# Keys by four wide products with transposes behind, own PSUM banks for the last sums, and a new order around the end of attention

## The chip, the cores and the metric

The kernel runs on the 8 cores of one Trainium2 chip. Each core gets 512 of the 4,096 tokens and runs the same program, with no exchange between cores. The metric is the device time in microseconds (us) of the slowest core. Five engines work side by side, each through its own queue in order: TensorE (PE in the profile), VectorE (DVE), ScalarE (ACT), GpSimd (POOL) and SyncE (SP), which issues the DMAs. Two granted TensorE clocks are possible, 1.2 and 2.4 GHz; the profile gives the granted clock as a share of full speed. Engines wait for each other through semaphores: `wait_ge(s, n)` holds an engine's queue until semaphore `s` has been raised `n` times.

## The reference

One layer of cross attention and a quantised linear layer, with residuals around both:

```python
x = x + attention(layernorm(x), ctx, ctx, mask, W_Q, W_K, W_V, W_O)   # 16 heads of 32, 128 keys
x = x + linear(layernorm(x), weight, bias)
# linear: x and weight are quantised in blocks of 32 to a 6-bit grid with a scale per block,
#         multiplied back by their scales, then x_d @ weight_d.T + bias
```

`x` is 2 x 2048 x 512, the context 2 x 128 x 512, all weights 512 x 512, all fp32.

## The kernel before

A core holds its 512 tokens as 4 tiles of 128 rows (index `i`), and the 512 features as 4 chunks of 128 (index `c` or `k`; a chunk is 4 heads). Everything is in SBUF; PSUM has 8 banks of 512 fp32 columns (`scores0`, `scores1` hold two each, then `bank4` to `bank7`). Most products run as three products of rounded parts (`_hi`, `_lo`), where the low part is what rounding left over; so each operand is written once by ScalarE (`hi`) and once by VectorE or GpSimd (`lo`).

The order of the work on each engine is written out by hand; nothing schedules it. The stages:

1. **Start.** SyncE loads the token tiles, the context and the weights. VectorE makes the layer norm of each tile (`x_stats`, `x_variance`, GpSimd's `rstd`, then `x_norm`), TensorE transposes it (`xT`), ScalarE and VectorE write `xnT_hi` and `xnT_lo`. TensorE also makes the keys, transposed, in 16 products of 128 columns (L924), in `bank_k` (bank 5); ScalarE copies them to `k2` (semaphore `k_hi`), VectorE writes the low part (`k_lo`) and then a row of constants up to `pick_max`. GpSimd spreads `k2` into `k_diag`.
2. **Queries and maxima.** Four chunks of queries, 12 products each (`first_queries` L942, `queries` L952). Behind each chunk, `maxima` (L970) multiplies the queries with `k_diag`, one product for each tile; VectorE reduces each to `row_max` (L705). Three banks take turns, so `maxima` number `n` waits for row maximum `n - 2`. Between them VectorE writes the low part of the queries (`queries_lo`) and, in `w_scales`, the block scales of the four row tiles of the linear layer's weight. `max_rows` transposes the maxima and ScalarE negates them.
3. **Attention by chunks.** `scores(c)`, ScalarE's `exps(c)`, `sum_up(c)` (sums of the exponentials, `bank_sum`), `weigh(c)` (`bank_pv`). VectorE's `reciprocals(c)` (L748 reciprocal, L750 `rec_hi`, L752 `rec_rows`, L758 `rec_wide`; for chunk 2 GpSimd writes `rec_wide`), then TensorE's `spread_reciprocals(c)` (L1045, `bank_ex`), then VectorE's `divide(c)` (L765), and `attnT` in two parts. Beside it `wf_rows(i)` transposes the dequantised weight rows, into `bank_wfT`, and `wf_hi_part`, `wf_lo_part` copy them out.
4. **Output projection.** `project(i, chunks)`, three products for each chunk (L878), into `bank_wo` (banks 0 to 3).
5. **Linear layer.** For each tile VectorE adds the residual (`residual`, L790), takes statistics (`x1_stats`, `x1_variance`) and block scales (`x_amax`, `x_scl`, `x_rscl`); ScalarE centres and rounds to the grid; GpSimd divides by the scales (`x_over`), takes `rstd` (`x_deviation`), and multiplies back (`x_times`, L397); TensorE transposes (`xdT_rows`) and multiplies (`feed_forward`, L1100); GpSimd adds the bias (`add_bias`, L459); VectorE adds the product (`output`, L823) and SyncE stores.

`keep_warm(n, bank)` issues `n` products whose result nobody reads.

Of the kernel before, what the change touches and what calls it, by code (L numbers as in the profile page):

```python
# [12 lines left out]
ALU = mybir.AluOpType  # L13
# [19 lines left out]
def attention_ffn(nc, x, ctx, mask, w_q, w_k, w_v, w_o, w_f, bias, out):  # L33
# [29 lines left out]
    with ExitStack() as es:  # L63
# [38 lines left out]
        ctxT = sb("ctxT", [P, KC, P])  # L102
        k2 = sb("k2", [P, 2, KC, P], F32R)
# [47 lines left out]
        bank_mask_col = bank[6]  # L151
        bank_warm = bank[7]
        bank_pv = bank[4]
        bank_wfT = bank[5]
        bank_ex = bank[6]
        bank_sum = bank[7]
# [38 lines left out]
        wk_in = [sem(f"wk_in{i}") for i in range(2)]  # L195
# [31 lines left out]
        k_full = sem("k_full")  # L227
        k_hi = sem("k_hi")
# [65 lines left out]
        def _(sp):  # L294
# [3 lines left out]
            def load_keys(h):  # L298
                sp.dma_start(wk_raw[:, :, half(h)], by_k(w_k)[:, :, half(h)]).then_inc(wk_in[h], 16)
# [7 lines left out]
            load_keys(1)  # L307
            for p in range(2):
                sp.dma_start(wq_raw[:, two(p), half(0)], by_k(w_q)[:, two(p), half(0)]).then_inc(wq_in[p], 16)
# [12 lines left out]
        def _(pool):  # L322
# [152 lines left out]
            x_rescale(3)  # L475
            add_bias(0)
            x_times(3)
# [5 lines left out]
        def _(act):  # L483
# [56 lines left out]
            def wf_hi_part(i):  # L540
                act.wait_ge(deqT_full, i + 1)
                copy(wf[0][:, :, col(i)], by_chunk(bank_wfT), wf_hi)
# [10 lines left out]
            round_to_grid(1)  # L553
            wo_high(0)
            queries_hi(3)
            for c in range(1, KC):
                wo_high(c)
# [5 lines left out]
            weighed_values(0)  # L563
            round_to_grid(2)
            wf_hi_part(0)
            round_to_grid(3)
            exps(2)
            weighed_values(1)
            wf_hi_part(1)
            def attn_high(c):  # L570
# [9 lines left out]
            wf_hi_part(2)  # L580
# [13 lines left out]
            centre(0)  # L594
            centre(1)
            wf_hi_part(3)
            round_to_grid(TILES)
# [11 lines left out]
        def _(dve):  # L609
# [49 lines left out]
            x_variance(2)  # L659

# [9 lines left out]
            x_norm(2)  # L670
            x_stats(3)
            x_variance(3)
            xnT_lo_part(1)
            x_norm(3)
# [5 lines left out]
            lo(k2[:, 1], by_chunk(bank_k), k2[:, 0], k_lo)  # L680
# [49 lines left out]
            def wf_lo_part(i):  # L730
                dve.wait_ge(wf_hi, i + 1)
                lo(wf[1][:, :, col(i)], by_chunk(bank_wfT), wf[0][:, :, col(i)], wf_lo)
# [3 lines left out]
            for c in range(1, KC):  # L736
# [5 lines left out]
                w_scales(c)  # L742
            for i in range(TILES):
                row_maxima(3, i)

            def reciprocals(c):
                dve.wait_ge(sum_full, c + 1)
                nc.vector.reciprocal(rec[:, c, :], bank_sum[:, 0:P]).then_inc(rec_ready, 1)  # L748
                dve.wait_ge(rec_ready, c + 1)
                nc.vector.tensor_copy(rec_hi[:, c, :], rec[:, c, :]).then_inc(rec_hi_ready, 1)  # L750
# [11 lines left out]
            def divide(c):  # L762
                dve.wait_ge(ex_full, c + 1)
                dve.wait_ge(pv_ready, c + 1)
                nc.vector.tensor_tensor(attn[:, c, :], attn[:, c, :], bank_ex, ALU.mult).then_inc(attn_ready, 1)  # L765
# [10 lines left out]
            wf_lo_part(0)  # L776
            reciprocals(1)
# [57 lines left out]
            x1_stats(0)  # L835
            x1_variance(0)
            x_amax(1)
# [9 lines left out]
            x_rscl(2)  # L847
            residual(3)
# [3 lines left out]
            x_lo(0)  # L852
# [5 lines left out]
            x_lo(1)  # L858
            output(0)
            x_lo(2)  # L860
            output(1)
            x_lo(3)
# [5 lines left out]
        def _(pe):  # L868
# [44 lines left out]
            last.then_inc(ctxT_full, 1)  # L913
            keep_warm(1, bank_warm)
            xT(0)
            keep_warm(2, bank_warm)
            xT(1)
            pe.wait_ge(ctxT_ready, 1)
# [278 lines left out]
```

## Time and profile before

| | us |
|---|---|
| median of 3 runs | 87.07 (86.27 to 87.59) |
| the profiled execution's own time | 86.06 |
| its span on the slowest core | 84.4 |
| spans of the 8 cores | 83.3 to 84.4 |
| busy on that core: PE, DVE, POOL, ACT | 76.5, 63.2, 45.7, 37.6 |
| granted clock of the 8 cores | 0.996 to 1.000 |

The span is the time from the first to the last instruction of the slowest core; the execution's own time is 1.66 us longer. Times in the rows below are from the start of the span. A busy TensorE need not be the bound: its products overlap, and the chain of waits says which engine ends last at each place.

### The profile page before, as it was taken

To read this page: it belongs to the slowest core of one execution; us is meant where nothing else is said; L and a number is where in the kernel's file an instruction comes from. 1 tells how busy PE (TensorE), PEld (TensorE's weight loads), DVE (VectorE), ACT (ScalarE), POOL (GpSimd) and SP (SyncE) were. 2 spreads that over 40 slices of the span, in tenths; PEclk is the share of its full clock that TensorE was granted. 3 is DMA by queue.
4 is the path that set the end of the run, shared out by engine and by line. 5 is a ranking of instruction groups with operands and counts; after the bars stand their busy time and mean duration, and the time that the engine had idled before them with its cause. 6 is when DMAs were issued, how large, how long until landed. Compare 5 with 4: busy or idle time off the path is not lost.

```text
span 84.4 us, 1436 instructions; the slowest of 8 cores (83.3 to 84.4 us)
## 1 busy us (share of the span) xinstructions
PE 76.5 (91%) x521; PEld 53.0 (63%) x521; DVE 63.2 (75%) x138; ACT 37.6 (45%) x58; POOL 45.7 (54%) x65
## 2 busy tenths in 40 slices
PE   2899957999999998999999997999999989999970
PEld 1457656988676883547373743456888766787760
DVE  2458959698999995995756989953799999706840
ACT  3301322772024149756998785242255366051100
POOL 6502402059993609998054057341017978999920
PEclk9999999999999999999999999999999999999999
DMA  0999989899896100000000000000000000001252
GB/s 9 253 185 261 306 236 355 252 337 318 271 356 70 35 0 0 0 0 0 0 8 0 0 0 8 0 0 0 0 0 4 4 8 0 0 0 73 103 224 98
DMA packets 5305, 7.96 MB, mean 94 GB/s; under 512 B 306, under 2 KB 2610, under 8 KB 5298
## 3 DMA queue, kind: packets, MB, share of 16 engines
q1 hardware_dynamic: 5296, 7.87, 32.7%
q8 instruction: 4, 0.07, 0.3%
q14 instruction: 3, 0.02, 0.1%
q10 hardware_dynamic: 2, 0.00, 0.0%
HBM read 6.82 MB, written 1.05 MB: 93 GB/s over the span
## 4 chain that ended last, share of the span: by engine, by line
PE 52%; DMA 11%; POOL 9%; ACT 8%; DVE 7%; issue 5%; SPq 2%; POOLq 2%; DVEq 0%
DMA x<-in_x 11%; PE scores L878 10%; PE scores L952 9%; PE scores L1001 4%; PE bank L970 4%; PE bank L871 4%; PE scores L942 3%; PE bank L986 3%; POOL xnT_lo L430 3%; PE scores L1100 3%; PE bank L1100 3%; ACT wv_raw L537 3%; PE bank L1032 2%; POOL x L459 2%; PE bank L924 2%
## 5 line engine op out<-in xcount | busy, mean ns | idle before, releaser
L705 DVE TENSOR_REDUCE row_max<-bank 128x4 f32<-128x512 f32 x16 | 9.9, 668 | 0.0
L348 POOL TENSOR_TENSOR rstd<-veps,mhalf 128x1 f32<-128x1 f32 x8 | 4.4, 552 | 8.4 <-DVE veps L620 8.4
L970 PE MATMUL bank<-k_diag,q 128*128 128x512 f32 x16 | 7.7, 490 | 0.0
L397 POOL TENSOR_TENSOR wf_raw<-grid,scl 128x512 f32<-128x512 fp8e4 x4 | 4.2, 1049 | 6.4 <-ACT grid L505 6.4
L386 POOL TENSOR_TENSOR ratio<-wq_raw,rscl 128x512 f32<-128x512 f32 x4 | 4.2, 1052 | 5.7 <-DVE rscl L722 5.7
L430 POOL TENSOR_TENSOR xnT_lo<-xn,xnT_hi 128x512 fp32r<-128x512 f32 x3 | 3.9, 1284 | 6.1 <-DVE xnT_hi L769 3.2
L878 PE MATMUL scores<-wo_hi,xnT_hi 128*128 128x512 f32 x16 | 6.7, 420 | 0.2 <-issue 0.2
L878 PE MATMUL scores<-wo_hi,xnT_lo 128*128 128x512 f32 x16 | 6.3, 394 | 0.0
L878 PE MATMUL scores<-wo_lo,xnT_hi 128*128 128x512 f32 x16 | 6.3, 394 | 0.0
L360 POOL TENSOR_TENSOR k_diag<-k,head_rows 128x512 fp32r<-128x512 f32 x4 | 4.2, 1054 | 3.9 <-ACT k L485 3.9
L885 PE MATMUL bank<-warm_tile 128*128 128x512 bf16 x9 | 4.7, 619 | 1.5 <-DVE warm_tile L634 1.5
L1100 PE MATMUL bank<-wf_hi,k_diag 128*128 128x512 f32 x16 | 5.5, 413 | 0.4 <-ACT k_diag L485 0.3
L1100 PE MATMUL scores<-wf_hi,k_diag 128*128 128x256 f32 (+1 forms) x24 | 5.8, 328 | 0.1
L505 ACT ACTIVATE grid<-ratio 128x512 fp8e4<-128x512 f32 x8 | 5.0, 624 | 1.9 <-POOL ratio L386 1.9
L748 DVE RECIPROCAL ctx_sb<-bank 128x128 f32<-128x128 f32 x4 | 3.8, 958 | 2.0 <-PE bank L1032 2.0
L485 ACT ACTIVATE k_diag<-bank 128x512 fp32r<-128x512 f32 x4 | 2.4, 598 | 6.5 <-PE bank L871 6.5
L459 POOL TENSOR_TENSOR x<-x,bias_rows 128x512 f32<-128x512 f32 x4 | 5.1, 1293 | 0.0
L403 POOL TENSOR_TENSOR wo_lo<-wo_raw,wo_hi 128x512 fp32r<-128x512 f32 x4 | 5.0, 1279 | 0.0
L924 PE MATMUL bank<-ctxT,wk_raw 128*128 128x128 f32 x32 | 4.1, 277 | 0.9 <-DMA wk_raw<-in_L_xattn_W_K 0.9
L397 POOL TENSOR_TENSOR wv_raw<-grid,dscl 128x512 f32<-128x512 fp8e4 x4 | 4.2, 1049 | 1.3 <-ACT grid L505 1.3
L386 POOL TENSOR_TENSOR ratio<-wf_raw,rscl 128x512 f32<-128x512 f32 x4 | 4.2, 1049 | 1.3 <-DVE rscl L722 1.3
L537 ACT ACTIVATE wv_raw<-scores,mask_bias 128x1024 f32<-128x1024 f32 x4 | 4.2, 1110 | 1.3 <-PE scores L1004 1.3
(131 smaller groups left out, 203.6 us busy)
## 6 DMA issues: line engine op xcount, KB each, us to landing
x<-in_x SPq DMA_DIRECT2D x4, 256.0 KB, 5.5
wk_raw<-in_L_xattn_W_K SPq DMA_DIRECT2D x2, 512.0 KB, 9.4
wf_raw<-in_L_ffn_weight SPq DMA_DIRECT2D x1, 1024.0 KB, 12.4
wv_raw<-in_L_xattn_W_V SPq DMA_DIRECT2D x1, 1024.0 KB, 12.1
wo_raw<-in_L_xattn_W_O SPq DMA_DIRECT2D x1, 1024.0 KB, 14.3
out_x<-x SPq DMA_DIRECT2D x3, 256.0 KB, 2.0
wq_raw<-in_L_xattn_W_Q SPq DMA_DIRECT2D x2, 256.0 KB, 9.7
wq_raw<-in_L_xattn_W_Q SPq DMA_DIRECT2D x1, 512.0 KB, 10.0
```

Of the source, the lines that this page charges most:

```text
L386: nc.gpsimd.tensor_tensor(blocks(ratio[:, m % 2, :]), blocks(src), per_block(rscl[:, m, :]), ALU.mult).then_inc(ratio_ready, 1)
L397: nc.gpsimd.tensor_tensor(blocks(dequantised(m)), blocks(grid[:, m % 2, :]), per_block(scl[:, m, :] if m < TILES else dscl[:, m - TILES, : ...
L403: nc.gpsimd.tensor_tensor(wo[1][:, c, :], wo_raw[:, c, :], wo[0][:, c, :].bitcast(F32), ALU.subtract).then_inc(wo_lo, 1)
L430: nc.gpsimd.tensor_tensor(attnT[1][:, c, :], attn[:, c, :], attnT[0][:, c, :].bitcast(F32), ALU.subtract).then_inc(attnT_lo[0], 1)
L459: nc.gpsimd.tensor_tensor(x1[:, i, :], x1[:, i, :], bias_rows[:], ALU.add).then_inc(bias_added, 1)
L537: nc.scalar.activation(probs_by_chunk[c % 2][:, 2 * two:2 * two + 2, :], bank_st[two][:], ACT.Exp, bias=mask_bias[:], scale=SCALE).then_in ...
L705: nc.vector.tensor_reduce(row_max[:, i, c // 2, c % 2:P:DH], bank_mx[n % 3].rearrange("p (h k) -> p h k", k=P), AX_X, ALU.max).then_inc(mx ...
L878: done = nc.tensor.matmul(dst, lhs(a, k), rhs(c, k), start=first and n == 0, stop=last and n == len(terms) - 1)
L924: last = nc.tensor.matmul(bank_k[:, col(c)], wk_raw[:, k, col(c)], ctxT[:, k, :], start=k == 0, stop=k == KC - 1)
L952: last = nc.tensor.matmul(bank_q[c % 2], wq[a][:, k, col(c)], xnT[b][:, k, :], start=k == 0 and n == 0, stop=k == KC - 1 and n == 2)
L970: nc.tensor.matmul(bank_mx[n % 3], q2[:, 0, c, col(i)], k_diag[:, c, :, :].rearrange("p h k -> p (h k)"), start=True, stop=True).then_inc( ...
L1100: done = nc.tensor.matmul(ff[:, columns], xdT[part][i % 2][:, k, :], wf[c][:, k, columns], start=part == 0 and k == 0 and c == 0, stop=par ...
```

## The change

- **Keys.** The key weight comes in four DMAs of 128 rows rather than two of 256 columns. `keys(k)` multiplies the context with one of these blocks of rows, 512 columns wide, and the four add up in `bank_k`. So the keys come out with keys as rows; ScalarE copies them (`k_rows`), and TensorE transposes them in four pieces into bank 6 (`bank_kT`), in the middle of the first chunk of queries. `k2` and its low part are read from there. `maxima` no longer waits for `k_lo`, `max_rows(0)` does.
- **Start on VectorE.** `x_stats(3)` stands before `x_norm(2)`; `x_norm(3)` before `xnT_lo_part(1)`.
- **Scales of the weight.** `w_scales` 1, 2 and 3 stand later on VectorE. On ScalarE one `round_to_grid` stands behind `queries_hi(3)`, two others later.
- **Banks.** The last `sum_up` has bank 2, the last `spread_reciprocals` bank 3, the last `wf_rows` bank 7; so the last sums and the last spread wait for nothing that read the old banks.
- **`rec_hi`** is the maximum of a tile with itself (tensor_tensor) rather than a copy.
- **End of attention.** The first chunks of `project` 0, 1 and 2 are spread between the last steps; `wf_rows(2)` stands behind the whole of `project(0)`; `xdT_rows(0)` in the middle of `project(3)`.
- **Linear layer.** `residual(0)` stands before `wf_lo_part(2)`, `x1_stats(0)` before `x_amax(0)`, `x_lo(0)` before `residual(3)`, `x_times(3)` before `add_bias(0)`. Three `keep_warm` products go.

```diff
-            for c in range(KC):
-                if c in (1, 2):
-                    xT(c + 1)
-                pe.wait_ge(wk_in[c // 2], 16)
-                for k in range(KC):
-                    last = nc.tensor.matmul(bank_k[:, col(c)], wk_raw[:, k, col(c)], ctxT[:, k, :], start=k == 0,
-                                            stop=k == KC - 1)
+            def keys(k):
+                if k == 0:
+                    pe.wait_ge(ctxT_ready, 1)
+                pe.wait_ge(wk_in[k], 16)
+                return nc.tensor.matmul(bank_k, ctxT[:, k, :], wk_raw[:, k, :], start=k == 0, stop=k == KC - 1)
...
+            def key_rows():
+                pe.wait_ge(k_rows_ready, 1)
+                transpose_chunks(bank_kT, k_rows[:]).then_inc(kT_full, 1)
...
+            act.wait_ge(k_full, 1)
+            copy(k_rows[:], bank_k, k_rows_ready)
             wq_part(1)
-            act.wait_ge(k_full, 1)
-            copy(k2[:, 0], by_chunk(bank_k), k_hi)
+            act.wait_ge(kT_full, 1)
+            copy(k2[:, 0], by_chunk(bank_kT), k_hi)
...
-            xnT_lo_part(0)
-            x_norm(2)
-            x_stats(3)
-            x_variance(3)
+            x_stats(3)
+            x_norm(2)
+            x_variance(3)
...
+            xnT_lo_part(0)
+            x_norm(3)
...
-                w_scales(c)
+                if c == 2:
+                    w_scales(1)
             for i in range(TILES):
                 row_maxima(3, i)
+            w_scales(2)
...
-                nc.vector.tensor_copy(rec_hi[:, c, :], rec[:, c, :]).then_inc(rec_hi_ready, 1)
+                nc.vector.tensor_tensor(rec_hi[:, c, :], rec[:, c, :], rec[:, c, :], ALU.max).then_inc(rec_hi_ready, 1)
...
             reciprocals(0)
             wf_lo_part(0)
+            w_scales(3)
...
-            wf_lo_part(2)
             residual(0)
             x1_mean(0)
-            residual(1)
-            x1_mean(1)
+            x1_stats(0)
             x_amax(0)
             x_scl(0)
             x_rscl(0)
-            x1_stats(0)
+            residual(1)
+            x1_mean(1)
             x1_variance(0)
+            wf_lo_part(2)
...
-            project(0, range(2))
+            project(1, range(0, 1))
+            project(0, range(1, 2))
             spread_reciprocals(3)
-            project(1, range(2))
+            project(1, range(1, 2))
+            project(2, range(0, 1))
             project(0, range(2, 3))
+            project(0, range(3, KC))
             wf_rows(2)
-            project(0, range(3, KC))
             project(1, range(2, KC))
-            project(2, range(KC))
+            project(2, range(1, KC))
             wf_rows(TILES - 1)
-            project(3, range(KC))
+            project(3, range(2))
             xdT_rows(0)
-            keep_warm(2, bank[0])
+            project(3, range(2, KC))
             feed_forward(0, 0)
```

TensorE around the keys, before (`scores<-ident,xn` is a transpose of a tile, `wq_hi` the first chunk of queries):

```order
L924 MATMUL bank<-ctxT,wk_raw 128x128 x4
L871 MATMUL scores<-ident,xn 128x128 x4
L924 MATMUL bank<-ctxT,wk_raw 128x128 x4
L871 MATMUL scores<-ident,xn 128x128 x4
L924 MATMUL bank<-ctxT,wk_raw 128x128 x8
L942 MATMUL scores<-xnT_hi,wq_hi 128x512 x4
```

and with the change:

```order
L929 MATMUL bank<-wk_raw,ctxT 128x512
L882 MATMUL scores<-ident,xn 128x128 x4
L929 MATMUL bank<-wk_raw,ctxT 128x512
L882 MATMUL scores<-ident,xn 128x128 x4
L929 MATMUL bank<-wk_raw,ctxT 128x512 x2
L960 MATMUL scores<-xnT_hi,wq_hi 128x512 x2
L960 MATMUL scores<-xnT_lo,wq_hi 128x512 x2
L960 MATMUL scores<-xnT_hi,wq_lo 128x512 x2
L882 MATMUL bank<-ident,k_rows 128x128 x4
L960 MATMUL scores<-xnT_hi,wq_hi 128x512 x2
```

Behind the last transposed tile stand two wide products in place of eight narrow ones, and the transposed keys now come behind six products of queries.

VectorE in the stage of maxima, before, from the second chunk's queries (the `amax`, `scl`, `rscl` rows are `w_scales`):

```order
L611 TENSOR_TENSOR q2<-scores1,q2 128x512
L705 TENSOR_REDUCE row_max<-bank7 128x4
L705 TENSOR_REDUCE row_max<-bank4 128x4
L710 TENSOR_REDUCE amax<-wf_raw 128x16
L716 TENSOR_SCALAR scl<-amax 128x16
L722 RECIPROCAL rscl<-scl 128x16
L705 TENSOR_REDUCE row_max<-bank5 128x4
```

and with the change, same place:

```order
L619 TENSOR_TENSOR q2<-scores1,q2 128x512
L713 TENSOR_REDUCE row_max<-bank7 128x4
L713 TENSOR_REDUCE row_max<-bank4 128x4
L713 TENSOR_REDUCE row_max<-bank5 128x4
L713 TENSOR_REDUCE row_max<-bank7 128x4
L619 TENSOR_TENSOR q2<-scores1,q2 128x512
L713 TENSOR_REDUCE row_max<-bank4 128x4
L713 TENSOR_REDUCE row_max<-bank5 128x4
L718 TENSOR_REDUCE amax<-wf_raw 128x16
```

The second tile's scales move behind four more row maxima.

VectorE at the start of the linear layer, before (the first row is `wf_lo_part(2)`, the second `residual(0)`):

```order
L611 TENSOR_TENSOR wf_lo<-bank,wf_hi 128x4x128
L790 SCALAR_TENSOR_TENSOR x,row_sum<-scores,x 128x512
L795 TENSOR_SCALAR nmean<-row_sum 128x1
L790 SCALAR_TENSOR_TENSOR x,row_sum<-scores,x 128x512
L795 TENSOR_SCALAR nmean<-row_sum 128x1
L710 TENSOR_REDUCE amax<-wq_raw 128x16
```

and with the change:

```order
L801 SCALAR_TENSOR_TENSOR x,row_sum<-scores,x 128x512
L806 TENSOR_SCALAR nmean<-row_sum 128x1
L811 BN_STATS stats<-x 128x6
L718 TENSOR_REDUCE amax<-wq_raw 128x16
L724 TENSOR_SCALAR scl<-amax 128x16
L730 RECIPROCAL rscl<-scl 128x16
L801 SCALAR_TENSOR_TENSOR x,row_sum<-scores,x 128x512
L806 TENSOR_SCALAR nmean<-row_sum 128x1
L623 BN_AGGR mv<-stats 128x2
L628 TENSOR_SCALAR veps<-mv 128x1
L619 TENSOR_TENSOR wf_lo<-bank,wf_hi 128x4x128
```

`wf_lo_part(2)` now stands ten instructions behind `residual(0)`.

## Rows read from the trace of the kernel before

**Rows 1.** The page's chain that ended last, shares of the span by engine.
```profile
PE 52%; DMA 11%; POOL 9%; ACT 8%; DVE 7%; issue 5%; SPq 2%; POOLq 2%; DVEq 0%
```

**Rows 2.** Chain in order of time, the start: start us, us, what.
```profile
3.12 9.02 DMA x<-in_x
...
13.93 0.56 DVE xn L631
...
14.53 0.66 PE scores L871 x4
15.19 1.79 PE bank L924 x16
16.97 2.81 PE scores L942 x12
```

**Rows 3.** Timeline, keys to first maxima: start us, us, engine, instruction, [idle before, releaser].
```profile
11.62 1.13 PE L924 MATMUL bank<-ctxT,wk_raw 128*128 128x128 f32 x8 [0.93 <-DMA wk_raw<-in_L_xattn_W_K]
...
17.01 0.60 ACT L485 ACTIVATE k<-bank 128x512 fp32r<-128x512 f32 x1 [0.15 <-PE bank L924]
...
21.05 1.30 POOL L355 TENSOR_TENSOR wq_lo<-wq_raw,wq_hi 128x512 fp32r<-128x512 f32 x1
...
21.77 0.61 DVE L716 TENSOR_SCALAR scl<-amax 128x16 f32<-128x16 f32 x1
...
22.58 1.22 DVE L705 TENSOR_REDUCE row_max<-bank 128x4 f32<-128x512 f32 x2
...
23.26 0.19 PEld L970 LDWEIGHTS bank<-k_diag,q 128*128 128x128 f32 x1 [0.42 <-DVE row_max L705]
```

**Rows 4.** Chain in order of time, end of the maxima to the first scores.
```profile
27.29 0.50 PE bank L970
...
31.20 0.52 ACT grid L505
...
33.55 0.97 PE scores L1001 x11
...
36.03 0.86 PE bank L986 x2
```

**Rows 5.** Timeline, end of attention, VectorE and GpSimd.
```profile
49.13 0.96 DVE L748 RECIPROCAL ctx_sb<-bank 128x128 f32<-128x128 f32 x1 [0.17 <-PE bank L1032]
...
50.12 0.23 DVE L750 CAST rec_hi<-ctx_sb 128x128 fp32r<-128x128 f32 x1
...
50.39 0.35 DVE L752 SCALAR_TENSOR_TENSOR rec_rows<-rec_hi,neg_low,ctx_sb 128x128 f32<-128x128 f32 x1
...
52.20 1.27 POOL L430 TENSOR_TENSOR xnT_lo<-xn,xnT_hi 128x512 fp32r<-128x512 f32 x1 [0.34 <-ACT xnT_hi L485]
...
52.42 1.13 DVE L750 CAST rec_hi<-ctx_sb 128x128 fp32r<-128x128 f32 x1
...
54.58 0.68 DVE L765 TENSOR_TENSOR xn<-xn,bank 128x512 f32<-128x512 f32 x1
...
56.01 1.30 POOL L430 TENSOR_TENSOR xnT_lo<-xn,xnT_hi 128x512 fp32r<-128x512 f32 x1 [2.53 <-ACT xnT_hi L485]
```

**Rows 6.** Chain in order of time, the output projection.
```profile
58.33 0.44 PE bank L871 x4
58.77 4.90 PE scores L878 x21
```

**Rows 7.** Timeline, the linear layer: residual, GpSimd's last products, last outputs.
```profile
59.43 0.69 DVE L611 TENSOR_TENSOR wf_lo<-bank,wf_hi 128x512 fp32r<-128x512 f32 x1 [1.44 <-ACT wf_hi L485]
...
60.04 0.68 DVE L790 SCALAR_TENSOR_TENSOR x<-scores,x 128x512 f32<-128x512 f32 x1
...
71.82 1.05 POOL L397 TENSOR_TENSOR wv_raw<-grid,dscl 128x512 f32<-128x512 fp8e4 x1 [0.40 <-ACT grid L505]
...
80.77 0.42 DVE L823 TENSOR_TENSOR x<-scores,x 128x256 f32<-128x256 f32 x1 [0.55 <-POOL x L459]
...
81.82 0.42 DVE L823 TENSOR_TENSOR x<-scores,x 128x256 f32<-128x256 f32 x1 [0.62 <-PE scores L1100]
```

More of the change, by code:

```diff
@@ L194, in attention_ffn @@
         ctx_in = sem("ctx_in")
-        wk_in = [sem(f"wk_in{i}") for i in range(2)]
+        wk_in = [sem(f"wk_in{i}") for i in range(KC)]
         wv_in = sem("wv_in")
@@ L475, in _ @@
             x_rescale(3)
+            x_times(3)
             add_bias(0)
-            x_times(3)
             add_bias(1)
@@ L563, in _ @@
             weighed_values(0)
+            wf_hi_part(0)
             round_to_grid(2)
[L565 to L566 removed]
             exps(2)
@@ L569, in _ @@
             wf_hi_part(1)
+            round_to_grid(3)
             def attn_high(c):
@@ L847, in _ @@
             x_rscl(2)
+            x_lo(0)
             residual(3)
@@ L858, in _ @@
             x_lo(1)
+            x_lo(2)
             output(0)
-            x_lo(2)
+            x_lo(3)
             output(1)
-            x_lo(3)
             output(2)
@@ L926, in _ @@
-            last.then_inc(k_full, 1)
-            def first_queries():
-                for part, (a, b) in enumerate(((0, 0), (1, 0), (0, 1))):
-                    for k in range(KC):
-                        if part == 0:
-                            if k == 0:
-                                pe.wait_ge(xnT_hi, TILES)
-                                pe.wait_ge(xnT_lo, TILES - 1)
-                            if k in (0, 2):
-                                pe.wait_ge(wq_hi, k // 2 + 1)
-                        if part == 1 and k in (0, 2):
-                            pe.wait_ge(wq_lo[0], k // 2 + 1)
-                        if part == 2 and k == 0:
+            keys(0)
@@ new lines, in _, with first_queries @@
+            xT(2)
+            keys(1)
+            xT(3)
+            keys(2)
+            last = keys(3)
+            last.then_inc(k_full, 1)
+            def key_rows():
+                pe.wait_ge(k_rows_ready, 1)
+                transpose_chunks(bank_kT, k_rows[:]).then_inc(kT_full, 1)
+            def first_queries(h):
+                for a, b in ((0, 0), (0, 1), (1, 0)):
+                    for k in (2 * h, 2 * h + 1):
+                        if k == 0 and (a, b) == (0, 0):
+                            pe.wait_ge(xnT_hi, TILES)
+                            pe.wait_ge(xnT_lo, TILES - 1)
+                        if k == 0 and (a, b) == (0, 1):
@@ L941, in first_queries @@
                             pe.wait_ge(xnT_lo, TILES)
+                        if k == 2 * h and (a, b) == (0, 0):
+                            pe.wait_ge(wq_hi, h + 1)
+                        if k == 2 * h and (a, b) == (1, 0):
+                            pe.wait_ge(wq_lo[0], h + 1)
                         last = nc.tensor.matmul(bank_q[0], wq[a][:, k, col(0)], xnT[b][:, k, :],
-                                                start=part == 0 and k == 0, stop=part == 2 and k == KC - 1)
-                last.then_inc(q_full, 1)
+                                                start=k == 0 and (a, b) == (0, 0),
+                                                stop=k == KC - 1 and (a, b) == (1, 0))
@@ L946, in queries @@
+                if h == 1:
+                    last.then_inc(q_full, 1)
             def queries(c, k):
@@ L976, in max_rows @@
                 pe.wait_ge(mx_ready, 2 * TILES * (g + 1))
+                if g == 0:
+                    pe.wait_ge(k_lo, 1)
                 for i in range(TILES):
@@ L1135, in _ @@
                 sum_up(c)
+                if c == KC - 1:
+                    project(0, range(0, 1))
                 spread_reciprocals(c - 1)
```

68 lines of the change are left out of this document (39 added, 29 removed).

## The prediction

> **What bounds the kernel now.** I read the chain that ended last first. TensorE holds 52% of it, and the rest goes in small shares to every other engine [rows 1]: the engines pass the work around, and a saving counts only where its engine stands on the chain. Then I read the chain in order of time at the three places that the change touches. At the start it is the last token tile: its DMA lands at 3.12 + 9.02 = 12.14, VectorE's norm of it starts at 13.93, the transposes at 14.53, then the last eight key products (16 passes, 1.79) end at 16.97 and the queries follow without a gap [rows 2]. In the maxima TensorE and VectorE are nearly level: the row maxima start at 22.58, and TensorE's next load waits 0.42 for the first [rows 3]. At the end of attention the chain runs through VectorE's reciprocals and GpSimd's low part, which ends at 56.01 + 1.30 = 57.31 [rows 5]. In the linear layer VectorE starts at 60.04 [rows 7]. GpSimd is the bound near its end: from 71.82 it runs one `x_times`, one `x_over`, the last scales, the last `x_times` and four `add_bias` without a break, and what comes out at 80.77 waits for it; only the last half tile, 81.82, waits for TensorE [rows 7].
>
> **The start, worked out.** In the new DMA order the last tile is behind 256 KB of key weight instead of 512 KB, so it takes the place that the end of the first half of that weight had. The product that waited for that half began at 11.62 [rows 3]. So the tile lands about 0.52 earlier. But `x_stats(3)` now stands before `x_norm(2)`, and the 0.56 of that norm (the duration of the row at 13.93 [rows 2]) falls between the statistics and the variance of tile 3. The two cancel: `xT(3)` starts near 14.57 instead of 14.53 and lasts 0.66. Behind it are two wide products. The value products have the same form and take 0.86 each on the chain [rows 4]. So the queries start at 14.57 + 0.66 + 1.72 = 16.95 against 16.97: no gain. Ends: 0.5 worse if the tile does not land earlier, 0.5 better if it gains a whole microsecond. What stands behind the new wait of `x_stats(3)` on VectorE is `x_norm(2)` and with it `xT(2)`, which TensorE has time for.
>
> **The keys come later.** Six of the twelve query products are half of 2.81, 1.40 [rows 2]. The four transposes take 0.44 (a transposed weight tile [rows 6]). The copy of the rows (0.60, as the `k` copy [rows 3]) is hidden by the six products, and the next weight copy on ScalarE stands behind it with time to spare. Then the copy to `k2` starts at about 16.95 + 1.40 + 0.44 + 0.04 = 18.83, against 17.01 [rows 3]: `k_hi` is 1.82 later. VectorE's low keys, its constants, the first queries' low part, and GpSimd's `k_diag` all hang on it, so the first row maximum, 22.58 [rows 3], moves by about the same. TensorE is only about 0.3 later up to there (+0.44 for the transposes, less the 0.02 and what the wide products save), so it now stands still some 1.8 at the fourth `maxima`, where it stood 0.42.
>
> **What of that is won back before the first scores.** The stall further on, a 0.50 at 27.29 where a product takes 0.23 in a row, goes, since VectorE has lost one `w_scales` before it: 0.27 [rows 4]. `queries_hi(3)` no longer stands behind a `round_to_grid`, 0.52 [rows 4]. So the first scores, 33.55 [rows 4], start 1.82 - 0.27 - 0.52, about 1.0 later. From there to the sums of chunk 2 the chain is TensorE and the exps, with no product changed. `w_scales` 2 and 3 stand in VectorE's waits there. I carry the 1.0.
>
> **End of attention.** `reciprocals(2)`, 49.13 [rows 5], comes 1.1 later, 0.1 of it from `w_scales(3)`. Each `rec_hi` costs more: a two-input operation of this size takes 0.35, the copy 0.23 [rows 5], so +0.13 on the chain for chunk 2. For chunk 3 the copy took 1.13, because it was held until GpSimd's operation of 52.20 to 53.47 ended [rows 5]; if the maximum is not held, it saves 0.77. So the division that ended at 54.58 + 0.68 = 55.26 [rows 5] ends 1.1 + 0.13 - 0.77 = 0.46 later. TensorE fills the wait with a chunk of `project(1)` and one of `project(2)`, 0.70 each (three of the 21 products in 4.90 [rows 6]). `wf_rows(2)`, 0.44, no longer stands before the end of `project(0)`. That end was 58.77 + 0.70 = 59.47 [rows 6] and becomes 59.47 + 0.46 - 0.44, some 59.5, or 59.2 where TensorE has no restart to pay; I take 59.4. The own banks of the last sums and spread free the spread from the division of chunk 2; but it is still behind `project(0)` on TensorE, so they cost and give nothing by themselves.
>
> **Linear layer.** `residual(0)` stood behind `wf_lo_part(2)` (59.43 + 0.69) and began at 60.04 [rows 7]. Now nothing is before it: 59.45, a gain of 0.6. The 0.6 of `wf_lo_part(2)` comes back inside the stage, and `x_lo(0)` before `residual(3)` delays the third tile's chain; so GpSimd's run that began at 71.82 [rows 7] begins where it did, within 0.1, and ends some 0.2 later, at about 80.9. There the tail changes: TensorE has some 0.9 less to do behind that point (the chunk done earlier, the `keep_warm` products), so the last half tile need not wait for it and comes right behind the one before: it ends near 81.85 instead of 81.82 + 0.42 = 82.24 [rows 7]. Gain 0.4. `xdT_rows(0)` in the middle of `project(3)` makes what is behind it wait for `x_times(0)`, some 0.5, in a stage where VectorE is the bound. Fewer `keep_warm` products cost nothing as long as the granted clock stays at its upper level, as it did on every core.
>
> **Sum.** 86.06 - 0.4 = 85.7 in the profiled execution's terms. That execution lies 1.0 below the median of the three runs; on the median the same gain gives 87.07 - 0.4 = 86.7, my forecast.
>
> **Rivals.**
>
> *The maximum is held just as the copy was.* No row of this trace has a two-input operation of VectorE from SBUF beside a GpSimd operation that reads, so nothing here excludes it. In the new order GpSimd's `attn_lo(1)` starts about 0.3 before the last `rec_hi` and takes 1.27 [rows 5]. Held to its end, `rec_hi` gives back the 0.77 and `rec_rows` comes 0.1 later still: the gain of 0.4 turns into +0.4, 87.5. The copy `attn_hi(0)` can be held in the same way: by my times it and GpSimd's `x_times`-like product for the third weight tile (1.05, same form as [rows 7]) want to start within 0.1 of each other; that would cost about 0.5. The Trainium skill speaks for this rival ("SBUF — State Buffer", "Who interferes with whom"): a VectorE instruction with two SBUF inputs contends with a GpSimd instruction that reads SBUF. By that rule the sum would be the 87.5 given here; the trace has only the copy's 1.13 beside 0.23.
>
> *Slower: the late keys are not won back.* Place: the fourth `maxima`. Price: 1.8 there, with the 0.79 that I count as won back lost, because VectorE, not TensorE, then sets the pace of the twelve maxima that are left. Together with the end's saving, +0.4; and +0.5 more if the tile lands no earlier: 88.0. It decides once VectorE's row maxima run without a pause from the first to the last. For it: VectorE is nearly level with TensorE there [rows 3]. Against it: two `w_scales` leave that stretch.
>
> *Clearly faster: the late keys are hidden.* If VectorE, rid of two `w_scales`, catches up before the first scores, the 1.0 goes; with the tile 0.5 earlier as well, 87.07 - 0.4 - 1.0 - 0.5 = 85.2. Against it: everything on VectorE between the keys and the first maximum stands in one queue behind `k_lo`.
>
> **How the numbers follow.** Forecast 86.7 with 0.45, the held maximum 87.5 with 0.25, late keys 88.0 with 0.15, hidden keys 85.2 with 0.15. Two per cent, 1.74 us, is about what a measurement of this kernel can tell from no change; that is 85.3 below and 88.8 above. Of the fast case most lies past its bound, with a little of the forecast's spread: faster 0.15. Of the late keys together with held operations a part passes 88.8: slower 0.08. Within: 0.77. The range takes in the fast case and the late one with the runs' spread: 85.1 to 88.3.
>
> **What the new profile would show.** The first product of queries at about 16.9; the copy to `k2` near 18.8; a wait of TensorE for `row_max` of over 1 us near 24; first scores about 1.0 later than 33.55; the last `rec_hi` at about 0.36 (right) or near 1 (the rival); `residual(0)` before 59.6; the last two outputs back to back, the first of them waiting for GpSimd. I am wrong if the last tile lands more than 0.9 earlier, if TensorE does not stand still near 24, or if GpSimd is no longer what the outputs wait for.

## The result and the profile after

The change made the kernel slower: 88.06 us against 86.84 (medians of six runs each), a ratio of 1.020 with a 95% interval of 1.016 to 1.024. So it is slower, clear of the noise; whether by more than two per cent is not decided. The profiled execution took 87.92, with a span of 86.2 on its slowest core. I had forecast 86.7 against the 87.07 of the kernel before, a small gain. Every ratio here leaves out disturbed executions (the cores of one die at a lower granted clock, or a time over 1.5% above the kernel's fastest; seven of best3's eleven), while the medians keep them.

Since the order on every engine is written out, one number describes each kernel well: the time from the first product of queries (the first L942 row before, L960 after) to the end of the last `output`. It is 82.24 - 16.73 = 65.51 before (the end from [rows 7]; the timeline has the first product at 16.73, the chain puts it at 16.97, where the last key product ends [rows 2]) and 83.93 - 16.28 = 67.65 after, and within a kernel the eight cores differ in it by 0.25 at most, but for one core of one experiment (best1) that lost 1.0 in the maxima, waiting for the DMA of the linear layer's weight. What differs more from core to core is when that first product starts. So the stretches of one profiled core can be compared directly. After, the start and the keys (timeline; start us, us, engine, instruction, [idle before, releaser]):

```profile
16.28 0.89 PE L960 MATMUL scores<-xnT_hi,wq_hi 128*128 128x512 f32 x2
16.74 0.60 ACT L491 ACTIVATE k_rows<-bank 128x512 f32<-128x512 f32 x1 [0.60 <-PE bank L929]
17.94 0.60 PE L882 MATMUL bank<-ident,k_rows 128*128 128x128 f32 x4
18.57 0.60 ACT L491 ACTIVATE k<-bank 128x512 fp32r<-128x512 f32 x1 [0.72 <-PE bank L882]
...
24.13 1.22 DVE L713 TENSOR_REDUCE row_max<-bank 128x4 f32<-128x512 f32 x2
24.81 0.19 PEld L987 LDWEIGHTS bank<-k_diag,q 128*128 128x128 f32 x1 [1.82 <-DVE row_max L713]
...
34.33 0.97 PE L1020 MATMUL scores<-q,k 32*128 32x512 f32 x12
```

The copy to `k2` starts 2.29 behind the first product of queries, where it was 17.01 - 16.73 = 0.28 [rows 3]; the first row maximum and TensorE's wait for it (1.82, was 0.42) follow. The first scores come 18.05 behind the first product, in place of 16.82 [rows 4].

The end of attention, answering to [rows 5] (the `ratio` and `wf_raw` rows are GpSimd's work on a weight tile, L436 is `attn_lo`):

```profile
46.09 1.05 POOL L392 TENSOR_TENSOR ratio<-wf_raw,rscl 128x512 f32<-128x512 f32 x1 [4.15 <-DVE rscl L730]
46.85 0.43 DVE L760 TENSOR_TENSOR rec_hi<-ctx_sb 128x128 fp32r<-128x128 f32 x1
47.09 1.09 POOL L403 TENSOR_TENSOR wf_raw<-grid,scl 128x512 f32<-128x512 fp8e4 x1
47.32 1.02 DVE L762 SCALAR_TENSOR_TENSOR rec_rows<-rec_hi,neg_low,ctx_sb 128x128 f32<-128x128 f32 x1
...
50.79 0.94 DVE L758 RECIPROCAL ctx_sb<-bank 128x128 f32<-128x128 f32 x1
51.76 0.29 DVE L760 TENSOR_TENSOR rec_hi<-ctx_sb 128x128 fp32r<-128x128 f32 x1
52.09 0.35 DVE L762 SCALAR_TENSOR_TENSOR rec_rows<-rec_hi,neg_low,ctx_sb 128x128 f32<-128x128 f32 x1
...
53.91 1.28 POOL L436 TENSOR_TENSOR xnT_lo<-xn,xnT_hi 128x512 fp32r<-128x512 f32 x1 [0.34 <-ACT xnT_hi L491]
54.07 1.26 DVE L760 TENSOR_TENSOR rec_hi<-ctx_sb 128x128 fp32r<-128x128 f32 x1
...
57.79 1.27 POOL L436 TENSOR_TENSOR xnT_lo<-xn,xnT_hi 128x512 fp32r<-128x512 f32 x1 [2.60 <-ACT xnT_hi L491]
58.42 1.19 DVE L619 TENSOR_TENSOR xnT_lo<-xn,xnT_hi 128x512 fp32r<-128x512 f32 x1 [0.70 <-ACT xnT_hi L491]
59.12 0.50 PE L889 MATMUL scores<-wo_hi,xnT_hi 128*128 128x512 f32 x1 [0.71 <-POOL xnT_lo L436]
60.82 0.69 DVE L801 SCALAR_TENSOR_TENSOR x<-scores,x 128x512 f32<-128x512 f32 x1 [1.21 <-PE scores L889]
```

Read the VectorE rows against the GpSimd row above each. With no GpSimd operation beside it the maximum takes 0.29 and `rec_rows` 0.35 (51.76, 52.09). Beside one that began before them they last until just after it ends: `rec_rows` to 48.34 where GpSimd ends at 48.18, the last `rec_hi` to 55.33 (GpSimd 55.19). The low part at 58.42 ends 0.55 behind GpSimd's 59.06. GpSimd's rows keep their length (1.28 and 1.27). The Trainium skill ("SBUF — State Buffer", "Who interferes with whom") says that a VectorE instruction with two inputs in SBUF contends with a GpSimd instruction that reads SBUF, and that the order of issue decides which of the two waits; the trace agrees, 1.26 against 0.29.

The linear layer, answering to [rows 7]:

```profile
69.22 1.05 POOL L403 TENSOR_TENSOR wv_raw<-grid,dscl 128x512 f32<-128x512 fp8e4 x1
69.38 0.92 DVE L724 TENSOR_SCALAR scl<-amax 128x16 f32<-128x16 f32 x1
...
70.50 0.63 DVE L619 TENSOR_TENSOR k_diag<-bank,k_diag 128x512 fp32r<-128x512 f32 x1
71.05 0.68 DVE L801 SCALAR_TENSOR_TENSOR x<-scores,x 128x512 f32<-128x512 f32 x1
...
73.98 1.05 POOL L403 TENSOR_TENSOR wv_raw<-grid,dscl 128x512 f32<-128x512 fp8e4 x1
...
78.03 5.03 POOL L465 TENSOR_TENSOR x<-x,bias_rows 128x512 f32<-128x512 f32 x4
...
83.17 0.76 DVE L834 TENSOR_TENSOR x<-scores,x 128x256 f32<-128x256 f32 x2 [0.55 <-POOL x L465]
```

`residual(3)` (71.05) now stands behind a held `scl` (0.92) and `x_lo(0)`, and GpSimd's run that began at 71.82 begins at 73.98: 13.16 behind `residual(0)`, where it was 11.78. The last two outputs come back to back, as expected.

All fourteen kernels, by stretches of the slowest core of their profiled run. The columns are starts of rows and differences between them: first product of queries (Q), from it to the first scores, to the reciprocal of chunk 2, to `residual(0)`, to the end of the last output, and the sum from Q on.

| kernel | Q | to scores | to rec(2) | to residual(0) | to end | from Q |
|---|---|---|---|---|---|---|
| before | 16.73 | 16.82 | 15.58 | 10.91 | 22.20 | 65.51 |
| after | 16.28 | 18.05 | 16.46 | 10.03 | 23.11 | 67.65 |
| keys_only | 15.93 | 18.79 | 15.59 | 10.92 | 22.18 | 67.48 |
| keys_undone | 16.11 | 16.06 | 16.48 | 10.02 | 23.09 | 65.65 |
| attn_only | 16.60 | 16.81 | 15.58 | 11.71 | 21.94 | 66.04 |
| lin_only | 16.67 | 16.81 | 15.61 | 10.38 | 23.08 | 65.88 |
| lin_undone | 16.40 | 18.04 | 16.47 | 11.70 | 21.91 | 68.12 |
| xlo_late | 15.40 | 18.07 | 16.47 | 10.03 | 23.80 | 68.37 |
| ws3_early | 16.53 | 18.06 | 15.60 | 10.35 | 23.09 | 67.10 |
| kT_early | 15.08 | 17.60 | 16.47 | 10.02 | 23.10 | 67.19 |
| rec_copy | 16.00 | 18.05 | 16.47 | 9.89 | 23.11 | 67.52 |
| best1 | 16.37 | 16.05 | 15.60 | 10.35 | 23.09 | 65.09 |
| best2 | 16.13 | 16.05 | 15.60 | 9.71 | 23.09 | 64.45 |
| best3 | 16.80 | 16.05 | 15.60 | 9.72 | 23.11 | 64.48 |

Against before, the changed kernel has -0.45 at the start, +1.23 up to the scores, +0.88 to the reciprocals, -0.88 to `residual(0)` and +0.91 in the linear layer: +1.69.

### The profile page after: what moved, and what is told of

It reads as the page before. It is cut to its first block and busy times, and to the rows that moved or that the text cites. A ratio compares the mean times of both kernels' runs of the same rounds, so it can differ in the third digit from the quotient of the medians.

```text
span 86.2 us, 1392 instructions; the slowest of 8 cores (84.7 to 86.2 us)
## 1 busy us (share of the span) xinstructions
PE 76.4 (89%) x498; PEld 51.3 (59%) x498; DVE 64.5 (75%) x138; ACT 38.0 (44%) x59; POOL 45.9 (53%) x65
## 5 line engine op out<-in xcount | busy, mean ns | idle before, releaser
L591 ACT ACTIVATE wq_raw<-x,nmean 128x512 f32<-128x512 f32 x4 | 2.9, 724 | 8.8 <-DVE nmean L806 8.8
L436 POOL TENSOR_TENSOR xnT_lo<-xn,xnT_hi 128x512 fp32r<-128x512 f32 x3 | 3.8, 1279 | 3.3 <-ACT xnT_hi L491 2.9
L987 PEld LDWEIGHTS bank<-k_diag,q 128*128 128x128 f32 x16 | 3.0, 188 | 3.4 <-DVE row_max L713 2.3
L882 PEld LDWEIGHTS scores<-ident,xn 128*128 128x128 f32 x16 | 2.7, 196 | 3.8 <-DVE xn L639 2.6
L929 PE MATMUL bank<-wk_raw,ctxT 128*128 128x512 f32 x8 | 4.8, 711 | 0.0
L972 PE MATMUL scores<-xnT_hi,wq_hi 128*128 128x512 f32 x12 | 4.8, 396 | 0.0
L972 PE MATMUL scores<-xnT_lo,wq_hi 128*128 128x512 f32 x12 | 4.7, 394 | 0.0
```

The costliest lines, as they stand in the source:

```text
L929: return nc.tensor.matmul(bank_k, ctxT[:, k, :], wk_raw[:, k, :], start=k == 0, stop=k == KC - 1)
L972: last = nc.tensor.matmul(bank_q[c % 2], wq[a][:, k, col(c)], xnT[b][:, k, :], start=k == 0 and n == 0, stop=k == KC - 1 and n == 2)
L987: nc.tensor.matmul(bank_mx[n % 3], q2[:, 0, c, col(i)], k_diag[:, c, :, :].rearrange("p h k -> p (h k)"), start=True, stop=True).then_inc( ...
```

## The experiments

The first theory: the late keys cost about 0.8, operations held by GpSimd about 1 at the end of attention, and the new order of the linear layer another 1. The rival: the late keys are absorbed, and the later stages make the whole loss.

**The keys alone, and everything but the keys.** keys_only is before with the new key products, transposes, DMA order and VectorE's start; keys_undone is the changed kernel without them.

```diff
+            act.wait_ge(k_full, 1)
+            copy(k_rows[:], bank_k, k_rows_ready)
             wq_part(1)
-            act.wait_ge(k_full, 1)
-            copy(k2[:, 0], by_chunk(bank_k), k_hi)
+            act.wait_ge(kT_full, 1)
+            copy(k2[:, 0], by_chunk(bank_kT), k_hi)
```

> The kernel before, with the new keys and the new start alone (DMA order, wide key products, transposes, VectorE's order of the first statistics). Theory (late keys): the copy to k2 starts near 18.6 and the first scores come 0.8 to 1.0 later than 33.55, because no round_to_grid has been moved away here perhaps 1.3 later; all of it reaches the end, 87.6 to 88.1 against 86.84 of the kernel before. Rival (the end of attention is set by something that does not hang on the first scores, and the loss is all made there and in the linear layer): first scores later, but the time within 0.3 of the kernel before.

> The changed kernel with the old keys and the old start. Theory (late keys): the first scores come at 33.55 or, without the round_to_grid ahead, near 33.0; 0.8 to 1.3 less than the changed kernel's 88.06, that is 86.8 to 87.3, still not faster than before because held operations and the order of the linear layer remain. Rival (the later stages alone make the loss): within 0.3 of 88.06.

Measured: keys_only 87.42 against 85.69 (another chip), ratio 1.020 (1.017 to 1.024); keys_undone 86.34, ratio 1.009 (1.006 to 1.012). The rival falls. Both runs are slower than I expected: 87.6 to 88.1 and 86.8 to 87.3 against 86.84 would be ratios of 1.009 to 1.015 and 1.000 to 1.005. keys_only's timeline shows the same shift and nothing won back:

```profile
11.29 0.69 DVE L632 BATCH_NORM_STATS2 stats<-x 128x6 f32<-128x512 f32 x1 [1.75 <-DMA x<-in_x]
...
15.93 0.89 PE L957 MATMUL scores<-xnT_hi,wq_hi 128*128 128x512 f32 x2
...
18.22 0.60 ACT L491 ACTIVATE k<-bank 128x512 fp32r<-128x512 f32 x1 [0.72 <-PE bank L879]
...
23.77 1.22 DVE L713 TENSOR_REDUCE row_max<-bank 128x4 f32<-128x512 f32 x2
24.45 0.50 PE L984 MATMUL bank<-k_diag,q 128*128 128x512 f32 x1 [1.38 <-DVE row_max L713]
```

From the first product to the scores it takes 18.79, +1.97, and from there on every stretch is that of before. The 0.75 that the changed kernel wins back there is not the late keys catching up: keys_undone has it too, without late keys (16.06 against 16.82). attn_only and lin_only, below, do not have it (16.81), so by elimination it belongs to the moved scales and `round_to_grid`; how much to which of the two was not tried.

**The transposes two products earlier** (four instead of six first).

```diff
-            first_queries(0)
-            key_rows()
-            first_queries(1)
+            first_queries(0, 4)
+            key_rows()
+            first_queries(4, 12)
```

> The changed kernel with the four transposes of the keys behind four of the twelve first query products instead of six. Theory (the late copy to k2 is carried to the end one for one): the copy starts 0.3 to 0.6 earlier than 2.29 behind the first product of queries, the first row maximum and the first scores as much earlier, and from that product to the end it is 0.3 to 0.6 shorter than 67.65. Rival (behind the stall of TensorE something else is late as well, such as the low queries or the weight scales): the copy is earlier, and the end is within 0.1 of 67.65 from that product on.

```profile
15.08 0.89 PE L961 MATMUL scores<-xnT_hi,wq_hi 128*128 128x512 f32 x2
16.27 0.60 PE L882 MATMUL bank<-ident,k_rows 128*128 128x128 f32 x4
16.91 0.60 ACT L491 ACTIVATE k<-bank 128x512 fp32r<-128x512 f32 x1 [0.25 <-PE bank L882]
...
32.68 0.97 PE L1021 MATMUL scores<-q,k 32*128 32x512 f32 x12
```

The copy starts 1.83 behind the first product instead of 2.29, the scores 17.60 instead of 18.05, the end 67.19 instead of 67.65: 0.46, 0.45, 0.46. Late keys are carried to the end one for one (one run: 86.28).

**`w_scales(3)` back ahead of the reciprocals.**

```diff
             w_scales(2)
+            w_scales(3)
...
             wf_lo_part(0)
-            w_scales(3)
```

> The changed kernel with w_scales(3) directly behind w_scales(2) rather than between reciprocals 0 and 1. Theory (held operations): the late w_scales(3) made GpSimd's ratio and product for that weight tile fall beside reciprocals(1), which held rec_hi and rec_rows there; now rec_rows(1) takes 0.35 in place of 1.02, the stretch from the reciprocal of chunk 1 to that of chunk 2 is 4.2 in place of 4.87, and from the first product of queries to the end it is 0.5 to 0.8 shorter than 67.65. Rival (the loss is the 1.1 of VectorE that w_scales(3) itself takes, wherever it stands, or GpSimd's work is held elsewhere): the stretch is short but reciprocals(0) or the first scores come as much later, and the whole is within 0.2 of 67.65.

```profile
46.03 0.96 DVE L759 RECIPROCAL ctx_sb<-bank 128x128 f32<-128x128 f32 x1 [0.53 <-PE bank L1051]
47.02 0.29 DVE L761 TENSOR_TENSOR rec_hi<-ctx_sb 128x128 fp32r<-128x128 f32 x1
47.35 0.35 DVE L763 SCALAR_TENSOR_TENSOR rec_rows<-rec_hi,neg_low,ctx_sb 128x128 f32<-128x128 f32 x1
```

`rec_rows(1)` takes 0.35 again, and the stretch from scores to rec(2) is back at 15.60, though reciprocals(0) came 0.96 later with two `w_scales` ahead of it. So the 0.88 came from where the scales stood. Most of it was GpSimd's work on the weight tile beside reciprocals(1): from the reciprocal of chunk 1 to that of chunk 2 it takes 4.16, as before, in place of 4.87, 0.71 less. The rest, some 0.16, was VectorE's own time for the scales: the reciprocal of chunk 1 starts 11.44 behind the scores in place of 11.59 (11.42 before).

From Q it is 67.10, only 0.55 less (one run, 87.66, with a late start at 16.53). The other 0.32 is lost again between rec(2) and `residual(0)` (10.35 in place of 10.03), because another operation is now held: the earlier `rec_hi(2)` falls beside GpSimd's `attn_lo(0)`, and takes 0.60 in place of 0.29. A part of the rival, held elsewhere, is true.

```profile
50.35 1.28 POOL L436 TENSOR_TENSOR xnT_lo<-xn,xnT_hi 128x512 fp32r<-128x512 f32 x1
51.18 0.60 DVE L761 TENSOR_TENSOR rec_hi<-ctx_sb 128x128 fp32r<-128x128 f32 x1
```

**The copy in place of the maximum.**

```diff
-                nc.vector.tensor_tensor(rec_hi[:, c, :], rec[:, c, :], rec[:, c, :], ALU.max)
+                nc.vector.tensor_copy(rec_hi[:, c, :], rec[:, c, :])
```

> The changed kernel with rec_hi copied as before in place of the maximum. Theory (copy and maximum are held alike until GpSimd's operation ends, and then run their own time): the last rec_hi 1.13 in place of 1.26, those that are not held 0.23 in place of 0.29, 67.4 to 67.6 from the first product of queries to the end, in place of 67.65. Rival (only the maximum is held in this order): last rec_hi 0.23, 66.7.

```profile
53.57 1.28 POOL L436 TENSOR_TENSOR xnT_lo<-xn,xnT_hi 128x512 fp32r<-128x512 f32 x1 [0.34 <-ACT xnT_hi L491]
53.73 1.20 DVE L760 CAST rec_hi<-ctx_sb 128x128 fp32r<-128x128 f32 x1
```

The copy is held like the maximum, 1.20; from Q it is 67.52, 0.13 less (one run, 87.52). The choice of operation is worth a tenth.

**The end of attention alone, the linear layer alone, and the changed kernel with the old linear layer.** attn_only is before with the banks, the maximum and the order of `project` and `wf_rows`; lin_only is before with the new order of the layer; lin_undone lacks that order.

```diff
             project(0, range(2, 3))
+            project(0, range(3, KC))
             wf_rows(2)
-            project(0, range(3, KC))
...
-            wf_lo_part(2)
             residual(0)
```

> The kernel before with the own banks, the maximum for rec_hi and the new order of the products at the end of attention, nothing else. Theory (this group costs 0.5, as the changed kernel without its linear layer's order shows between the reciprocal of chunk 2 and the end, 33.64 against 33.11): 65.9 to 66.1 from the first product of queries to the end, in place of 65.51, residual(0) 0.5 to 0.8 later because wf_rows(2) stands behind project(0) and wf_lo_part(2) before residual(0). Rival (the banks free the last spread and it gains): 65.3 or less.

> The kernel before with the new order of the linear layer alone. Theory (the groups add up: it gains 0.5): 65.0 from the first product of queries to the end. Rival (it only pays back what the late wf_rows(2) of the other group costs, since without that wf_lo_part(2) is early anyway and its 0.6 is only moved): 65.4 to 65.8.

> The changed kernel with the old order of the linear layer (residual(0) behind wf_lo_part(2), x_lo(0) behind residual(3), x_times(3) behind add_bias(0), xdT_rows(0) behind project(3), two keep_warm products there). Theory (the new order costs): residual(0) 0.6 later, near 61.4, but GpSimd's last run starts 11.8 after it instead of 13.2, so near 73.2 instead of 73.98; the last half tile waits for TensorE again, about 0.3; together 87.4 to 87.8 against 88.06. Rival (the layer is late only because it starts late, and the waits in it follow from the phase between the engines): GpSimd's run starts 13 after residual(0), and the time is 88.4 to 88.7.

attn_only took 66.04 from Q (its profiled run 86.48), +0.53. VectorE waits there, through ScalarE's copy, for `wf_rows(2)`, which is now behind `project(0)`:

```profile
60.10 0.69 DVE L611 TENSOR_TENSOR wf_lo<-bank,wf_hi 128x512 fp32r<-128x512 f32 x1 [2.27 <-ACT wf_hi L485]
60.70 0.68 DVE L790 SCALAR_TENSOR_TENSOR x<-scores,x 128x512 f32<-128x512 f32 x1
```

lin_only took 65.88 (one run, 86.56), +0.37: `residual(0)` is 0.53 earlier and the layer behind it 0.88 longer. My theory that it gains 0.5 by itself fell, the rival held. lin_undone took 68.12, ratio 1.027 (1.020 to 1.034), 0.47 more than the changed kernel. In the layer itself the theory held: GpSimd's run starts 11.50 behind `residual(0)`, not the rival's 13, and from there to the end it is 1.20 shorter. But `residual(0)` comes 1.67 later, not 0.6, since `wf_lo_part(2)` ahead of it waits for `wf_rows(2)`. The two groups belong together: each alone costs, and both together 33.14 from rec(2) to the end, against 33.11 before.

**`x_lo(0)` back behind `x1_variance(2)`.**

```diff
-            x_lo(0)
             residual(3)
             x1_mean(3)
             x1_stats(2)
             x1_variance(2)
+            x_lo(0)
```

> The changed kernel with x_lo(0) back behind x1_variance(2), nothing else. Theory (x_lo(0) ahead of residual(3) delays the third tile's chain, which feeds GpSimd's last run): residual(3) 0.6 earlier, GpSimd's last run 0.4 to 0.7 earlier than 73.98, the time 87.4 to 87.7. Rival (scl of a tile held by GpSimd, or rstd, sets that run, whatever stands before residual(3)): within 0.2 of 88.06. Second rival (the first feed_forward then waits for x_lo(0) and TensorE becomes the last): slower than 88.06.

Ratio 1.029 (1.025 to 1.034), 68.37 from Q: 0.72 worse. GpSimd's `x_times(2)` does come 0.60 earlier behind `residual(0)` (12.56), but the next one comes 0.68 later (16.9 in place of 16.21):

```profile
72.13 1.43 PE L1125 MATMUL bank<-wf_hi,k_diag 128*128 128x512 f32 x5 [1.40 <-DVE k_diag L619]
...
72.70 0.90 DVE L724 TENSOR_SCALAR scl<-amax 128x16 f32<-128x16 f32 x1
...
75.67 0.60 ACT L491 ACTIVATE k_diag<-bank 128x512 fp32r<-128x512 f32 x1 [3.45 <-PE bank L882]
76.17 0.63 ACT L511 ACTIVATE grid<-ratio 128x512 fp8e4<-128x512 f32 x1
76.87 1.04 POOL L403 TENSOR_TENSOR wv_raw<-grid,dscl 128x512 f32<-128x512 fp8e4 x1 [1.05 <-ACT grid L511]
```

TensorE waits 1.40 for the late `x_lo(0)`; the next tile's transposes stand behind those products, ScalarE's `x_hi(1)` waits 3.45 for them, and the last `round_to_grid` stands behind `x_hi(1)`. The second rival held. I had blamed `x_lo(0)` for the layer's loss; where the change has it, it saves 0.7.

What the 0.91 of the layer is made of is not settled: `scl` held 0.75, `wf_lo_part(2)` inside (0.6) and `residual(1)` behind tile 0's scales are candidates that I did not try apart. The traces show where the loss arises. In all ten kernels with the new order the third tile's `scl` starts 8.5 to 8.6 behind `residual(0)` and takes 0.92; in the four with the old order it starts at 7.9 and takes 0.17. The later start puts it beside GpSimd's `x_times(1)`, and it ends 1.43 later (0.68 + 0.75). GpSimd's run starts 1.38 later; but in xlo_late, with the same `scl`, only 0.78, so how much of this lateness is carried stays open.

**What these point to.** best1 is keys_undone with `w_scales(3)` early; best2 has `divide(2)` inside the time in which the last `rec_hi` is held; best3 is best2 with the new start, its 16 narrow key products taken block by block, without transposes.

```diff
                 nc.vector.reciprocal(rec[:, c, :], bank_sum[c][:, 0:P]).then_inc(rec_ready, 1)
+                if c == KC - 1:
+                    divide(2)
                 dve.wait_ge(rec_ready, c + 1)
...
             reciprocals(3)
-            divide(2)
```

> The changed kernel with the old keys and the old start, and with w_scales(3) directly behind w_scales(2). If both theories hold (late keys 1.97, operations held beside reciprocals(1) 0.7), it takes 64.9 to 65.1 from the first product of queries to the end, where the kernel before takes 65.51 and the changed kernel with the old keys 65.67: 0.4 to 0.6 faster than the kernel before, a ratio of 0.993 to 0.996. If the moved scales were not the cause, the ratio stays near 1.009.

> The same as best1, with divide(2) on VectorE between the last reciprocal and the last rec_hi, that is inside the time in which rec_hi is held. Theory (what is late at the end of attention is the low part of chunk 2 on GpSimd, behind the held rec_hi): divide(2) 2.2 earlier, project(0) ends 0.4 to 0.6 earlier, though rec_wide(3) may be held instead; the whole 0.3 to 0.6 shorter than best1. Rival (another hold takes its place: the low part of chunk 2 now runs beside rec_wide(3) and delays the last division): within 0.2 of best1 or slower.

> best2 with the new start but without wide products and transposes: the key weight in four blocks of 128 rows, 16 products of 128 columns taken block by block into one bank, the keys transposed as they come, VectorE's new order of the first statistics. Theory (the start gains by the DMA order and VectorE's order, the loss is the detour of the keys alone): first product of queries at 14.8 to 15.0 on the median core in place of 15.7, with one core in five about 1 later as in all runs of the new start; the copy to k2 0.3 behind it; 64.5 from there to the end; slowest core 0.3 to 0.6 earlier than best2, a ratio of 0.982 to 0.986 to the kernel before. Rival (the first queries then wait for the query weight or its low part, which the later keys gave time to land): 64.5 grows by what the start gains, and the ratio stays at 0.989.

best1: 65.09 from Q, as expected, but a ratio of 0.998 (0.994 to 1.001), which cannot be told from the kernel before. best2: 85.01 against 85.74, ratio 0.989 (0.985 to 0.994), 64.45 from Q; it beats both kernels.

```profile
51.23 1.28 POOL L430 TENSOR_TENSOR xnT_lo<-xn,xnT_hi 128x512 fp32r<-128x512 f32 x1 [0.35 <-ACT xnT_hi L485]
51.47 0.69 DVE L770 TENSOR_TENSOR xn<-xn,bank 128x512 f32<-128x512 f32 x1
52.07 0.58 DVE L755 TENSOR_TENSOR rec_hi<-ctx_sb 128x128 fp32r<-128x128 f32 x1
```

The division, which reads one operand from a PSUM bank, runs its 0.69 beside GpSimd's operation; `rec_hi` behind it waits only for what is left. The Trainium skill ("SBUF — State Buffer", "Who interferes with whom") says that a VectorE instruction with at most one input in SBUF, outside the two-port modes, does not contend with GpSimd; the trace agrees for this one.

best3: the same 64.5 from Q and a ratio of 0.989 (0.984 to 0.994), so it gains nothing over best2. Neither expectation held: the ratio is not my 0.982 to 0.986, and the 64.5 did not grow as in the rival. Its first product starts at 14.89 on the median core (best2: 15.8, the mean of the middle two), but at 16.80 on the slowest (16.13). The start gains on most cores, and the metric is the slowest. On that core, 6, no DMA holds tile 3: `x_stats(3)` starts at 10.47 without a wait. It is TensorE that is late. The same transposes and key products on core 6, then on core 4:

```profile
10.33 1.11 PE L877 MATMUL scores<-ident,xn 128*128 128x128 f32 x4
11.24 1.92 PE L930 MATMUL bank<-ctxT,wk_raw 128*128 128x128 f32 x8
...
9.71 0.66 PE L877 MATMUL scores<-ident,xn 128*128 128x128 f32 x4 [0.62 <-DVE xn L633]
10.20 1.06 PE L930 MATMUL bank<-ctxT,wk_raw 128*128 128x128 f32 x8
```

Up to 13.5 its rows take nearly twice as long, though the granted clock of the stretch reads 1.00, the upper level. TensorE had stood idle for 0.81 before the first transpose. Of the 1.92 by which core 6 is later than core 4, 0.62 was there at that point; the other 1.3 come with the long rows. What makes them long no run shows; none puts back the one `keep_warm` product that the new start lacks.

## Why the prediction was wrong

- **The start, no gain:** wrong. I had the last tile land 0.52 earlier, and over 0.9 was to show me wrong. On the slowest core its DMA lands 6.8 behind its issue at 3.1, at 9.9 in place of 12.14: 2.2 earlier. `x_norm(3)` starts at 12.64 in place of 13.93. The first product gains only 0.45, because TensorE on that core has the long rows of best3 (1.12 for the transposes at 10.27, 0.66 on core 2). The median core (mean of the middle two) went from 15.73 to 15.13 in the two profiled runs. In other runs a late core still waits for the tile, as I had assumed (1.75 in keys_only).
- **The keys 1.82 later, carried as 1.0:** the mechanism was right. The copy is 2.01 later, as the transposes start 1.66 behind the first product and not 1.40; the stall at the fourth `maxima` is the 1.8 forecast; 0.74 to 0.77 is won back against 0.79. The forecast of +1.0 to the scores was +1.23 from Q on.
- **"`reciprocals(2)` comes 1.1 later, 0.1 of it from `w_scales(3)`":** this step failed. It is 1.66 later in the span. I moved `w_scales(3)` at the price of its VectorE time and forgot what hangs on it: GpSimd's two operations on that tile, which then fall on reciprocals(1) and hold them. From the scores on it cost 0.88, not 0.1: some 0.16 was VectorE's time, near what I had counted, and 0.71 the hold.
- **"If the maximum is not held, it saves 0.77":** this step failed; the rival "held just as the copy was" is what happened, 1.26 in place of 0.36. I had given it 0.25. The row of the copy (1.13) was the nearest one, and I put the hold at nothing for the maximum without a row that said so. Another row of the kernel before showed that not only the copy is held: a `scl`, beside GpSimd's `wo_lo` (32.80 to 37.78), takes 1.31 at 35.27, where others take 0.17. The rule of the Trainium skill cited there ("SBUF — State Buffer", "Who interferes with whom") gave 87.5 and was right on this step.
- **`residual(0)` at 59.45:** it came at 60.82, 1.37 later: 0.56 more up to rec(2) and some 0.8 behind it, about what the held `rec_hi` costs (1.26 - 0.36 = 0.9).
- **The linear layer "begins where it did":** this step failed in size. I charged the moved `wf_lo_part(2)` with its 0.6, to be paid by an earlier `residual(0)`, and let `x_lo(0)` go; the run began 1.38 later behind `residual(0)`. The tail was right: 0.47 shorter from that run on (83.93 - 73.98 = 9.95 against 10.42), outputs back to back, the first waiting for GpSimd.

Stretch by stretch, forecast and measured: start 0 and -0.45, to the scores +1.0 and +1.23, to rec(2) +0.1 and +0.88, to `residual(0)` -1.7 and -0.88, to the end +0.2 and +0.91. The misses add up to 2.1, from -0.4 to +1.69. That 88.06 lies next to the 88.0 of the rival "the late keys are not won back" is chance: 0.74 to 0.77 was won back. The mechanism of the forecast stood on the keys; the loss that it left out is held operations and the layer. The 1.97 of the keys is shown by keys_only and kT_early, the 0.88 by ws3_early, of which 0.55 remains to the end; that best2 gains by using the held time is shown; the split of the layer's 0.91 stays open. That the own banks by themselves give nothing was not tried apart.

## What to carry to other kernels

Where the order on every engine is fixed, measure from one anchor to the end and compare stretches: behind the first scores the eight cores of a run agree here to 0.06 us in each stretch, so 0.1 us can be read from a single trace, while times of whole runs scatter with the start. When a step is moved, follow what other engines do once it is done, and lay their operations beside those that they would hold (GpSimd's beside VectorE's here); put into a held time something that reads from PSUM. A detour that makes one operand later costs its whole delay when everything behind it stands in one queue (2.01 later and 1.97 carried, in keys_only).

## What was not expected of the hardware

A held VectorE operation takes the rest of GpSimd's operation and then its own time or less: a `scl` of 128x16, 0.17 alone, took 0.92 and ended 0.03 behind GpSimd's; the maximum 0.14, `rec_rows` 0.16, the 512-column low part 0.55 behind. A division with one operand in PSUM was not held by the very operation that held the maximum behind it (0.69 in best2). And from the first product of queries on eight cores agree to 0.25 in 65 us, but for that one core of best1; what differs is the start. On some cores a DMA is late: tile 3 (1.75 in keys_only) or the query weight (0.72 on core 5 of the changed kernel). On others TensorE's first rows take nearly twice as long (1.92 in place of 1.06 in best3), at a granted clock of 1.00.
